# A four-layer graph network: GpSimd's per-group wait asked in the middle of the group, with one more condition

### What does this kernel compute?

```python
edge_index = jnp.stack([src, dst])
h = relu(layernorm(x)); x = x + L0(h, edge_index, edge_weight, edge_weight_n2)  # cosine-weighted sum
h = relu(layernorm(x)); x = x + L1(h, edge_index, edge_type)   # 8 relations, attention
h = relu(layernorm(x)); x = x + L2(h, src, dst)                # gated sum and maximum
h = relu(layernorm(x)); x = x + L3(h, edge_index)              # 4-head attention, then a feed-forward
# inside L1, L2, L3, per edge:  row = table[src[e]]; a term of dst[e]; segment sum/max over dst
```

### What was edited?

`gather` takes a step number and a set of waits that it asks ahead of that step. In layers 1 to 3 the wait for a group's slot and indices is asked inside the group before it, ahead of the sixth gather (layer 1) or the third (layers 2 and 3). The same place also asks that the store of the group before has landed (layer 1), or that all fills of the groups before are done (layers 2 and 3). Layer 0's adds ask, ahead of the third add of 17 groups from group 43 on, for six tallies more each time. The last four groups of each layer are unrolled.

```diff
+STEP_IN = 2
-            def gather(n, table, rows, word, h):
+            def gather(n, table, rows, word, h, at, *within):
                 for k in range(K):
+                    if k == at:
+                        ready(*within)
                     pool.indirect_dma_start(out=rows[:, h, k, :], ...
@@ add0
                     for k in range(K):
+                        if w >= 6 and k == STEP_IN and 0 < g - 6 * GW <= (NG + 5) // 6:
+                            ready((tallied, min(NG + 1, 6 * (g - 6 * GW))))
                         pool.indirect_dma_start(out=weights0[:, :], ...
@@ layer 1
+            def following(g, s, uses):
+                return g + 1, (s + 1) % 4, (uses[0] + (1 if s == 3 else 0),)
+            def free1(g, s, uses):
+                return (ring_in[s], uses[0] * 16 + 16), *(((kept[s], uses[0] * 16),) if late(g, 4) else ())
             def gather1(g, s, uses):
-                ready((ring_in[s], uses[0] * 16 + 16), *(((kept[s], uses[0] * 16),) if late(g, 4) else ()))
-                gather("1a", tab1, g1, M_REL, s)
-            quads(pool, gather1)
+                if isinstance(g, int) and g == 0:
+                    ready(*free1(g, s, uses))
+                last = isinstance(g, int) and g == NG - 1
+                behind = (s - 1) % 4
+                stored = (kept[behind], (uses[0] - (1 if s == 0 else 0)) * 16 + 16)
+                gather("1a", tab1, g1, M_REL, s, 5, *(() if isinstance(g, int) and (g == 0 or last1(g - 1)) else (stored,)),
+                       *(() if last else free1(*following(g, s, uses))))
+            quads(pool, gather1, apart=4)
@@ layer 2 (layer 3 alike, with filled3 and free3)
+            def free2(g, s, uses):
+                return (ring_in[s], (uses[0] + past("2", s)) * 16 + 16), *(((summed2, g - 3), (made2, g - 3)) if late(g, 4) else ())
             def gather2(g, s, uses):
-                ready((ring_in[s], ...), *(((summed2, g - 3), (made2, g - 3)) if ... else ()))
-                gather("2", tab2, g2, M_SRC, s)
-            quads(pool, gather2)
+                if isinstance(g, int) and g == 0:
+                    ready(*free2(g, s, uses))
+                last = isinstance(g, int) and g == NG - 1
+                gather("2", tab2, g2, M_SRC, s, STEP_IN, (filled2, g * K), *(() if last else free2(*following(g, s, uses))))
+            quads(pool, gather2, apart=4)
```

More of the change, by code:

```diff
@@ L801, in _ @@
             hold(2, rows2, hold2)
+            def free2(g, s, uses):
+                return (ring_in[s], (uses[0] + past("2", s)) * 16 + 16), *(((summed2, g - 3), (made2, g - 3)) if late(g, 4) else ())
             def gather2(g, s, uses):
-                ready((ring_in[s], (uses[0] + past("2", s)) * 16 + 16),
-                      *(((summed2, g - 3), (made2, g - 3)) if not isinstance(g, int) or g >= 4 else ()))
-                gather("2", tab2, g2, M_SRC, s)
-            quads(pool, gather2)
+                if isinstance(g, int) and g == 0:
[3 more added lines that the diff above has]
+            quads(pool, gather2, apart=4)
             whole_segments(2, state2, 2, open_sum[:, 0:2 * D])
@@ L817, in _, with free3 @@
             hold(3, rows3, hold3)
+            def free3(g, s, uses):
+                return (ring_in[s], (uses[0] + past("3a", s)) * 16 + 16), *(((summed3, g - 3), (work3, (g - 4) * STEPS3 + READS3), (kept[s], (uses[0] + groups_at(s) - 1) * 16)) if late(g, 4) else ())
             def gather3(g, s, uses):
[L821 to L824, removed]
+                if isinstance(g, int) and g == 0:
+                    ready(*free3(g, s, uses))
+                last = isinstance(g, int) and g == NG - 1
+                gather("3a", tab3, g3, M_SRC, s, STEP_IN, (filled3, g * K), *(() if last else free3(*following(g, s, uses))))
+            quads(pool, gather3, apart=4)
             pool.wait_ge(weights_set, 2)
```

### What does the profiler show before the change?

How to read it: one execution, slowest core, us unless ns; L and a number is a source line. 1 busy time by engine, 2 the same in 40 slices (tenths; PEclk the granted TensorE clock), 3 DMA queues, 4 the chain that set the end, 5 groups by cost and what they waited for, 6 DMA issues and landing times.

```text
span 4995.5 us, 62563 instructions
## 1 busy us (share of the span) xinstructions
PE 2735.6 (55%) x10678; PEld 1349.9 (27%) x10678; DVE 3877.4 (78%) x10542; ACT 1050.4 (21%) x2428; POOL 3472.6 (70%) x3645
## 2 busy tenths in 40 slices
PE   5854257678950000054444444456777777739992
PEld 3532112237850000031111111132333333313331
DVE  8875999978999866366777777747788878879993
ACT  0000022216850155312222222220000000013331
POOL 6777777737777777767777777747777777715652
PEclk9999977779985555576776677778989989969996
DMA  9420066623222466428888888738999999929980
GB/s 353 158 85 16 1 217 235 235 86 126 54 52 54 129 202 203 124 64 288 285 283 283 284 291 286 271 115 304 310 307 310 311 306 309 305 93 328 332 308 22
DMA packets 458410, 1039.70 MB, mean 208 GB/s; under 512 B 129581, under 2 KB 247829, under 8 KB 428140
## 3 DMA queue, kind: packets, MB, share of 16 engines
q1 hardware_dynamic: 167594, 579.38, 32.4%
q0 software_dynamic: 131968, 217.09, 15.4%
q10 hardware_dynamic: 158658, 241.42, 14.0%
HBM read 559.03 MB, written 476.15 MB: 207 GB/s over the span
## 4 chain that ended last, share of the span: by engine, by line
POOL 38%; issue 20%; PE 16%; DVE 13%; DMA 10%; DVEq 1%; ACT 1%; POOLq 0%; ACTq 0%; SPq 0%
POOL arena L719 22%; POOL weights L761 15%; DMA arena<-tab,ring 8%; PE psum L1377 5%; PE psum L1378 5%; PE psum L1458 4%; DVE arena L2465 2%; DVE arena L1806 1%; DVE arena L2156 1%; DVE arena L2262 1%; DVE arena L2248 1%; DVE arena L2266 1%; DVE arena L2373 1%; DVEq L111 1%; DVE arena L1968 0%
## 5 line engine op out<-in xcount | busy, mean ns | idle before, releaser
L719 POOL DMA_INDIRECT arena<-tab,ring x2352 | 2280.1, 969 | 717.4 <-issue 703.0
L1377 PE MATMUL psum<-arena,ident 128*128 128x512 f32 x1176 | 736.4, 713 | 799.0 <-DMA arena<-tab,ring 614.7
L1806 DVE SCALAR_TENSOR_TENSOR arena<-arena,ns 128x64 f32<-128x64 f32 (+2 forms) x2351 | 871.5, 371 | 297.7 <-ACT arena L973 91.7
L761 POOL DMA_INDIRECT weights<-arena x784 | 765.1, 976 | 264.5 <-issue 238.5
L1378 PE MATMUL psum<-arena,ident 128*128 128x512 f32 x1176 | 685.2, 668 | 0.0
L1377 PEld LDWEIGHTS psum<-arena,ident 128*128 128x128 f32 x1176 | 247.7, 224 | 1188.7 <-issue 979.2
L831 POOL TENSOR_TENSOR arena<-arena,score 128x256 f32<-128x256 f32 x294 | 232.5, 815 | 246.4 <-issue 124.8
L2373 DVE SCALAR_TENSOR_TENSOR arena<-psum,rowb 128x1024 f32<-128x1024 f32 x196 | 239.2, 1220 | 198.5 <-PE psum L1378 197.7
L1458 PE MATMUL psum<-arena,ident 128*128 128x512 f32 x784 | 362.7, 609 | 54.1 <-DVE arena L2465 53.7
L1378 PEld LDWEIGHTS psum<-arena,ident 128*128 128x128 f32 x1176 | 258.2, 220 | 352.0 <-issue 352.0
L1951 DVE SCALAR_TENSOR_TENSOR arena<-iota_row,base,psum 128x200 f32<-128x200 f32 x784 | 277.3, 420 | 20.1 <-DVE arena L1951 12.3
(11 more groups left out here) (430 smaller groups left out, 4419.5 us busy)
## 6 DMA issues: line engine op xcount, KB each, us to landing
put<-zero SPq DMA_DIRECT2D x98, 1040.0 KB
arena<-put SPq DMA_DIRECT2D x98, 1040.0 KB
spill<-arena ACTq DMA_DIRECT2D x98, 1024.0 KB, 5.5
arena<-spill SPq DMA_DIRECT2D x98, 1024.0 KB
state<-arena ACTq DMA_DIRECT2D x147, 512.0 KB
weights<-zero SPq DMA_DIRECT2D x32, 1600.0 KB, 18.3
arena<-weights SPq DMA_DIRECT2D x32, 1600.0 KB, 7.0
put<-zero SPq DMA_DIRECT2D x14, 3584.0 KB
```

Of the source, the lines that this page charges most:

```text
L719: pool.indirect_dma_start(out=rows[:, h, k, :], out_offset=None, in_=table[:, :], in_offset=bass.IndirectOffsetOnAxis(ap=ring[:, h, word + ...
L761: pool.indirect_dma_start(out=weights0[:, :], out_offset=bass.IndirectOffsetOnAxis(ap=words0[:, g, k:k + 1], axis=0), in_=words0f[:, g, K ...
L1377: pe.matmul(place, lhsT=ident[:, :], rhs=rows_of[0][:, s, columns, 0:width], start=True, stop=False)
L1806: beats.add(dve.scalar_tensor_tensor(out=rows[:, s, k, :], in0=before, scalar=mark(ns, g, k), in1=rows[:, s, k, :], op0=ALU.mult, op1=ALU. ...
```

### How fast was the old version?

| what | value |
|---|---|
| time, median of 3 | 4996.85 us (4991.26 to 4996.98) |
| the profiled execution's own time | 4997.25 us |
| its span | 4995.5 us |
| GpSimd (POOL) busy | 3472.6 us, 70% |
| VectorE (DVE) busy | 3877.4 us, 78% |
| TensorE (PE) busy | 2735.6 us, 55% |
| layer 0's indirect adds, L761 | 784, 976 ns mean |
| a store of layer 1, from issue to landing | 2.0 us least, 2.1 median, 4.5 most |
| the chain that ended last | POOL 38%, issue 20%, PE 16%, DVE 13%, DMA 10% |
| of it, line L719 (gathers) | 22%; inside 1150 to 2200 us 68.9% |

### What happened to the run time?

The kernel now needs 0.60% more time.

| | before | after |
|---|---|---|
| median | 4991.85 us (8 runs, 4985.28 to 4996.98) | 5020.81 us (8 runs, 5019.17 to 5029.42) |
| ratio | | 1.0060, 95% interval 1.0049 to 1.0071 |
| the profiled execution, and its span | 4997.25, 4995.5 us | 5020.02, 5018.3 us |
| gathers of layer 1, first to last start | 981.6 us | 1006.7 us |
| of layer 2 | 997.9 us | 1003.2 us |

The kernel became 29 us slower. Three further executions of the kernel after are not among the eight: 5020.02, 5024.36 and 5047.85 us. Nothing here explains the last. The gathers' row of the costliest groups answers to the earlier trace rows; its columns are busy time and mean ns, then idle time before it and its releaser ("issue": no wait that the profile shows).

What follows compares the result with a forecast made beforehand. GpSimd was taken to bound the gathers of layers 1 to 3. 4997 us plus 9 us (layer 1's store stall) plus 4 us (fills in layers 2 and 3) gave 5010 us; the prediction was 5008 us, range 4988 to 5032.

Steps and rivals of the forecast that it cites:

- moving the edge wait has nothing to take away: Layers 1 to 3, group edge: the wait is already met when asked, hidden in the 0.30 us gap ahead of every gather.
- The rival way: Layers 2 and 3: middle wait shortens gathers, half of some 45 us returns, 4975 us; faster by over 0.2% given 0.13.
- the tallies in layer 0 are ahead of what the adds ask: Layer 0's adds: near 490 us 11 tallies are there where 6 are asked, by 650 us all 98.
- the fills in layers 2 and 3 stall GpSimd now and then: Layers 2 and 3: fills only keep level with gathers, so stalls of a microsecond now and then, 4 us in all.
- The stall behind the large store of the edge weights: Layer 1: a group's store leaves only at 1722.06, so the new wait stands from about 1714.8 to 1724.2, 9 us.
- Usually free: Layer 1's store condition: store landed about 4.6 us after the last gather, against 6.25 us at which the sixth gather asks.

### Why the prediction held its direction and missed a part of the size

The main cause of the 29 us is the condition, new in layer 1, that the store of the group just gathered has landed before the sixth gather of the next. With that condition alone taken out the kernel took 4996.74 us instead of 5020.81; with it alone put into the kernel before, 5015.71 instead of 4990.27. Asking, with as many waits, for the store of the group before that one gave 4996.64 us.

The forecast was 5008 us (4988 to 5032), slower by over 0.2% the likeliest; 5020.81 us lies in the range and above the centre, because layer 1's part was set at 9 us where it was 25. The time came nearer than the change did: a growth of 11 us was forecast and 29 measured. The start was 4996.85 us, the median of three executions, where eight gave 4991.85; that the start was 5 us high made up for some of it, by luck.

- **That moving the edge wait has nothing to take away** was right. The gap ahead of a gather is 0.30 us at the edge and inside a group alike, before and after, and the gathers' busy time is 2280.1 against 2278.1 us. The rival way, in which the middle placement would shorten gathers of layers 2 and 3 (4975 us), did not happen: mean 969 ns in both.
- **That the tallies in layer 0 are ahead of what the adds ask** was right: idle before the adds 264.5 and 264.0 us.
- **That the fills in layers 2 and 3 stall GpSimd now and then, 4 us in all,** did not show in the profiled execution: 75 waits ended by a fill, none above the ordinary gap. Traces of other versions with the same code in layer 3 do show it, but for less: with layer 1's condition asked ahead of the eighth gather, four waits of 0.78 to 1.04 us there end by a fill, 2.4 us over the ordinary gap together. That about 4 us came about all the same is luck, for they were another wait. The slot of group 1 is now asked for inside group 0, when its indices are only being loaded: 3.9 us at the start of layer 2 and 1.8 us at that of layer 3, 5.1 us over the ordinary gap.
- **The stall behind the large store of the edge weights** was read rightly off one late store of the kernel before (1722.06 where 1711 was due). Forecast 9 us, measured 10.59 - 0.3 = 10.3 us. Sending that store twice made the wait 24.5 us in the changed kernel and 2.75 us in the old one, so transfer and condition make it together (the 2.75 us ended by an index load, not by a store).
- **"Usually free" in the rest of layer 1** is the step that failed, twice. It set 4.6 us of latency against 6.25 us of slack with the median of a store (2.1 us) and a quiet landing of the gathers (2.5 us). The slack was about right: 7.5 us from the start of a group's last gather to the place of the sixth of the next, less 1.0 us of hand-over, is 6.5 us. The latency was not. First, a second transfer of 6272 KB, a load, runs at the start of the layer, and the first group lands 11.84 us after the start of its last gather instead of 2.5: 7.56 - 0.3 = 7.3 us. The kernel before shows the same, with the load and then the first group's store on SyncE's timeline:

```profile
1158.22 0.33 SPq L599 DMA_DIRECT2D arena<-put  x1
1177.85 0.35 SPq L603 DMA_DIRECT2D spill<-arena  x1
```

That store left as late as in the kernel after, and the 4 slots had hidden it. Second, from 1740 us DMA is 68% busy; landing and store take up to 3.33 + 4.61 us, and nine waits of 0.67 to 1.71 us add 7.5 us. The most that a store of the kernel before took, 4.5 us, was already too much for 6.5 us with 2.5 us of landing ahead of it. That each of these waits is the store condition is shown, since none is there without it; that the load and the busy DMA make the landings late is read from their times, and no run changed either of them.

Sum of layer 1: 10.3 + 7.3 + 7.5 = 25.1 us, against 9 forecast. This accounts for layer 1 and not for the whole: the spans of the two profiled executions differ by 22.8 us, 25.1 in layer 1's gathers, 5.3 in layer 2's, -2.2 in layer 3's and -5.4 outside them, while the medians differ by 29.

The Trainium skill, DMA: Bandwidth & Descriptors, Anatomy of one DMA — SWDGE (gpsimd) path, sets the fixed cost of a transfer that GpSimd issues at about 2.0 us. The quiet landing is near it: 2.54 us from the start of a group's last gather. The same page, Queues, rings and completion order, says that each DMA engine takes turns between the queues it has work for, packet by packet. By that one would expect (an inference) that a small transfer need not wait for the end of a large one on another queue. What was measured is nearer to waiting for its end: a gathered group landed 14.76 us after the start of its last gather, and its store left at 1719.33 us, where the large store, sent at 1700.97 us, ended after 17.9 us. It is no strict rule: with the condition asked ahead of the eighth gather a group landed 6.7 us before the large store's end, but its own store then took 7.68 us and landed 1.1 us after that end.

What stays open: with the store condition gone the kernel still took 4996.74 us, 1.0015 of the one before (1.0005 to 1.0024), some 6 us more. Its trace shows the index wait at the start of layer 2 (3.2 us) and of layer 3 (1.9 us). Over all traces, layer 2's gathers took 996.7 to 999.8 us in the three with the wait at the edge and 999.6 to 1003.2 us in the five with it in the middle, some 3 us more; layer 3's took 1009.3 to 1013.4 and 1010.4 to 1012.2 us, no more. Whether the two waits make up the 6 us was not tried.

### What carries over to other kernels?

Here a condition that was met when it was asked cost nothing that a trace shows, at the edge or in the middle of a group: what sets its price is its slack. Compare the slack with the slowest landing of the stretch, not with the median, and look for every large transfer on any queue beside it; a buffer ring of four slots hides a lateness that a condition on the newest item exposes. Asking for an item one group older took 24 us off here and left as many waits.

### What did the runs show that I had not expected?

- Eight gathers of 128 rows of 256 bytes (32 KB each) landed 14.76 us after the last was started while one 6272 KB store ran, against 2.54 us in a quiet stretch. With two such stores back to back, the 256 KB store of the group took 15.36 instead of 2.1 us.
- In the kernel before with that store sent twice, an 8 KB load of indices took 11.9 us beside the second copy.
- Two stores of 6272 KB sent back to back landed after 17.5 and 33.5 us, so the second ended some 16 us after the first.
